# Cross-attention and a quantised linear layer: the mask added by TensorE, one exponential over the tile, VectorE subtracts maxima and sums

## The edit

TensorE opens the scores' bank with a bf16 product of the identity and a prepared tile `shut`, which holds -3.0e38 where the mask is 0 and 0 elsewhere; the score products add onto it. VectorE finds the maxima and subtracts them in the bank. ScalarE does one exponential over 128 x 512 in place of eight with a bias and an accumulated sum each. VectorE makes the sums with a reduction ahead of the reciprocal. The order of the steps on every engine stays as it is.

```diff
--- before.py
+++ after.py
@@ -123,8 +123,9 @@
         PH, PL = sb("PH", [128, 512], F32R), sb("PL", [128, 512], F32R)
         VH, VL = sb("VH", [128, 2, TILES, 256], F32R), sb("VL", [128, 2, TILES, 256], F32R)
         AH, AL = sb("AH", [128, 2, 8, 2, SEQ], F32R), sb("AL", [128, 2, 8, 2, SEQ], F32R)
-        raw_mask, mk = sb("raw_mask", [128, TILES * 128], I32), sb("mk", [128, TILES * 128], F32)
+        raw_mask, shut = sb("raw_mask", [128, TILES * 128], I32), sb("shut", [128, 2, TILES * 128], BF16)
         ident, zeros = sb("ident", [128, 128], F32), sb("zeros", [128, 128], BF16)
+        ident16 = sb("ident16", [128, 128], BF16)
 
         fk = sb("fk", [128, FFN_TILES, EMB], F32)
         qa, qb = sb("qa", [128, EMB], F32), sb("qb", [128, 2, EMB], F32)
@@ -163,8 +164,8 @@
 
         v_zero, v_const, v_pos, v_stat, v_xn, v_fn = (sem(n) for n in ("v_zero", "v_const", "v_pos", "v_stat", "v_xn", "v_fn"))
         v_xl, v_cl, v_qc, v_kc, v_ol, v_mk = (sem(n) for n in ("v_xl", "v_cl", "v_qc", "v_kc", "v_ol", "v_mk"))
-        v_sm, v_mx, v_ri, v_pn, v_pl, v_vl, v_al = (sem(n) for n in (
-            "v_sm", "v_mx", "v_ri", "v_pn", "v_pl", "v_vl", "v_al"))
+        v_i16, v_mx, v_sb, v_sum, v_ri, v_pn, v_pl, v_vl, v_al = (sem(n) for n in (
+            "v_i16", "v_mx", "v_sb", "v_sum", "v_ri", "v_pn", "v_pl", "v_vl", "v_al"))
         v_ql, v_ul, v_qz, v_ac, v_fl, v_y = sem("v_ql"), sem("v_ul"), sem("v_qz"), sem("v_ac"), sem("v_fl"), sem("v_y")
 
         g_ql, g_kl, g_ul, g_qs, g_qr, g_ks, g_kr = (sem(n) for n in (
@@ -376,6 +377,10 @@
 
                 if g:
                     pe.wait_ge(v_pl, g)
+                else:
+                    pe.wait_ge(v_i16, 1)
+                    pe.wait_ge(v_mk, 2)
+                pe.matmul(pS[:, :], ident16[:, :], shut[:, :, :].rearrange("p h n -> p (h n)"), start=True, stop=False)
                 for t in range(TILES):
                     for hp in range(2):
                         for b in range(2):
@@ -383,7 +388,8 @@
                             made = pe.matmul(
                                 pS[:, at:at + 64],
                                 qT[:, g % 2, 2 * t + b, 2 * hp:2 * hp + 2].rearrange("p h q -> p (h q)"),
-                                kT[:, g % 2, 128 * t + 64 * b:128 * t + 64 * b + 64], start=True, stop=True)
+                                kT[:, g % 2, 128 * t + 64 * b:128 * t + 64 * b + 64], start=False,
+                                stop=(t, hp, b) == (TILES - 1, 1, 1))
                 made.then_inc(e_s, 1)
 
             def turn_probs(g):
@@ -617,12 +623,8 @@
                 act.copy(kx[64:128, g % 2], pKV[0:64, 0:TOKENS]).then_inc(a_kx, 1)
 
             def exponentials(g):
-                act.wait_ge(v_mx, g + 1)
-                s8 = pS[:, :].rearrange("p (a k) -> p a k", a=8)
-                for a in range(8):
-                    made = act.activation(s8[:, a], s8[:, a], ACT.Exp, bias=nmx[:, a:a + 1],
-                                          accum_out=rsum[:, a:a + 1])
-                made.then_inc(a_ex, 1)
+                act.wait_ge(v_sb, g + 1)
+                act.activation(pS[:, :], pS[:, :], ACT.Exp).then_inc(a_ex, 1)
 
             def probs_high(g):
                 act.wait_ge(e_pt, g + 1)
@@ -790,23 +792,21 @@
                     dve.wait_ge(e_s, g - 1)
                 dve.tensor_tensor(kT[:, g % 2], pKV[:, 0:TOKENS], COS[:, :], ALU.mult).then_inc(v_kc, 1)
 
-            def mask_and_maximum(g):
+            def subtract_maximum(g):
                 dve.wait_ge(e_s, g + 1)
-                if g == 0:
-                    dve.wait_ge(v_mk, 1)
-                s3 = pS[:, :].rearrange("p (h n) -> p h n", h=2)
-                dve.scalar_tensor_tensor(s3, mk[:, :].unsqueeze(1).broadcast_to([128, 2, 256]), MASKED, s3,
-                                         ALU.mult, ALU.add).then_inc(v_sm, 1)
-                dve.wait_ge(v_sm, g + 1)
-                dve.tensor_reduce(nmx[:, :], pS[:, :].rearrange("p (a k) -> p a k", a=8), AX.X, ALU.max,
-                                  negate=True).then_inc(v_mx, 1)
+                s8 = pS[:, :].rearrange("p (a k) -> p a k", a=8)
+                dve.tensor_reduce(nmx[:, :], s8, AX.X, ALU.max, negate=True).then_inc(v_mx, 1)
+                dve.wait_ge(v_mx, g + 1)
+                dve.tensor_tensor(s8, s8, nmx[:, :].unsqueeze(2).broadcast_to([128, 8, 64]), ALU.add).then_inc(v_sb, 1)
 
             def probabilities(g):
                 dve.wait_ge(a_ex, g + 1)
+                s8 = pS[:, :].rearrange("p (a k) -> p a k", a=8)
+                dve.tensor_reduce(rsum[:, :], s8, AX.X, ALU.add).then_inc(v_sum, 1)
+                dve.wait_ge(v_sum, g + 1)
                 dve.reciprocal(rinv[:, :], rsum[:, :]).then_inc(v_ri, 1)
                 dve.wait_ge(v_ri, g + 1)
-                dve.tensor_tensor(probs[:, :].rearrange("p (a k) -> p a k", a=8),
-                                  pS[:, :].rearrange("p (a k) -> p a k", a=8),
+                dve.tensor_tensor(probs[:, :].rearrange("p (a k) -> p a k", a=8), s8,
                                   rinv[:, :].unsqueeze(2).broadcast_to([128, 8, 64]), ALU.mult).then_inc(v_pn, 1)
 
             def probs_low(g):
@@ -948,12 +948,15 @@
             q_low(3)
             key_cos(1)
             dve.wait_ge(d_mask, 16)
-            dve.tensor_scalar(mk[:, :], raw_mask[:, :], 0.0, None, ALU.is_equal).then_inc(v_mk, 1)
+            for h in range(2):
+                dve.tensor_scalar(shut[:, h], raw_mask[:, :], 0.0, MASKED, ALU.is_equal, ALU.mult).then_inc(v_mk, 1)
+            dve.wait_ge(d_eye, 16)
+            dve.tensor_copy(ident16[:, :], ident[:, :]).then_inc(v_i16, 1)
             query_cos(2)
             q_low(4)
             values_low(0)
             query_cos(3)
-            mask_and_maximum(0)
+            subtract_maximum(0)
             quantise_some(0, 1)
             v_low(1)
             query_cos(4)
@@ -966,7 +969,7 @@
             o_low(1)
             values_low(1)
             quantise_some(4, 5)
-            mask_and_maximum(1)
+            subtract_maximum(1)
             out_low(0)
             key_cos(3)
             quantise_some(5, 8)
@@ -982,7 +985,7 @@
                 late = QUANT_DONE[m + 1] - QUANT_AT_END[m]
                 if g < GROUPS:
                     query_cos(2 * g)
-                mask_and_maximum(m)
+                subtract_maximum(m)
                 if g == GROUPS:
                     out_low(m - 1)
                 quantise_some(QUANT_DONE[m], by_exp)
```

## The computation

```python
q = rope(layernorm(x) @ Wq)              # 32 heads of 128
k = rope(ctx @ Wk)                       # 8 heads, each used by 4 query heads
v = ctx @ Wv
scores = einsum('bhqd,bhkd->bhqk', q, k) / sqrt(128)
scores = where(mask == 0, -1e9, scores)  # int mask, 64 x 64 for each sequence
attn = softmax(scores, axis=-1)
x = x + einsum('bhqk,bhkd->bhqd', attn, v) @ Wo
# then: x = x + layernorm(x) @ dequantised(quantised(kernel)) + bias
```

## The kernel as it stood

| what | value |
|---|---|
| median of 3 runs | 197.42 us (197.2 to 197.85) |
| profiled execution, span of the slowest core | 195.7 us |
| TensorE matmuls busy | 166.4 us (85%) |
| VectorE busy | 164.0 us (84%), 226 instructions |
| GpSimd busy | 134.9 us (69%) |
| ScalarE busy | 106.3 us (54%), 255 instructions |
| chain that ended last, by engine | VectorE 44%, TensorE 28%, GpSimd 10%, issue 6%, ScalarE 6%, DMA 4% |
| masking, `pS<-mk,pS` on VectorE (L798) | 8 of 688 ns |

### Its profile

How to read it: one execution, slowest core, us unless ns; L and a number is a source line. 1 busy time by engine, 2 the same in 40 slices (tenths; PEclk the granted TensorE clock), 3 DMA queues, 4 the chain that set the end, 5 groups by cost and what they waited for, 6 DMA issues and landing times.

```text
span 195.7 us, 3121 instructions; the slowest of 8 cores (191.5 to 195.7 us)
## 1 busy us (share of the span) xinstructions
PE 166.4 (85%) x1160; PEld 151.2 (77%) x1160; DVE 164.0 (84%) x226; ACT 106.3 (54%) x255; POOL 134.9 (69%) x101
## 2 busy tenths in 40 slices
PE   7369999997982997999839996996849999699984
PEld 8269999996852986898738975895748897577973
DVE  1575468979899899999999999999998769995764
ACT  2174977597850756642677549370573547554220
POOL 0643399999999699784488998972387253964070
PEclk9957999999798599999999999999966999969999
DMA  5899999999105032253041910040000500030003
GB/s 136 269 317 325 336 347 321 328 337 298 41 13 203 0 111 59 101 214 107 3 161 32 254 41 0 20 194 3 0 2 0 212 6 0 0 104 3 3 0 107
DMA packets 8030, 24.51 MB, mean 125 GB/s; under 512 B 1040, under 2 KB 1552, under 8 KB 7888
## 3 DMA queue, kind: packets, MB, share of 16 engines
q1 hardware_dynamic: 7632, 23.99, 37.4%
q0 software_dynamic: 96, 0.26, 0.5%
q10 hardware_dynamic: 288, 0.07, 0.2%
HBM read 23.79 MB, written 0.52 MB: 124 GB/s over the span
## 4 chain that ended last, share of the span: by engine, by line
DVE 44%; PE 28%; POOL 10%; issue 6%; ACT 6%; DMA 4%; SPq 0%; DVEq 0%; ACTq 0%
PE pO L427 6%; DVE qb L873 6%; DVE OL L832 6%; DVE qb L869 5%; POOL qT L1060 4%; DMA QR<-wq 4%; POOL qx L1055 3%; PE pS L383 3%; PE pQ L343 3%; DVE qT L781 3%; DVE qb L863 2%; DVE qb L877 2%; DVE qa L865 2%; DVE qb L867 2%; DVE nmx L801 2%
## 5 line engine op out<-in xcount | busy, mean ns | idle before, releaser
L1055 POOL TENSOR_TENSOR qx<-qx,SIN 128x512 f32<-128x512 f32 x16 | 23.8, 1489 | 25.3 <-ACT qx L610 25.3
L300 PE MATMUL pQ<-XH,QH 128*128 128x256 f32 x120 | 35.7, 297 | 0.0
L301 PE MATMUL pQ<-XL,QH 128*128 128x256 f32 x120 | 35.0, 292 | 0.0
L302 PE MATMUL pQ<-XH,QL 128*128 128x256 f32 x120 | 35.0, 291 | 0.0
L1060 POOL TENSOR_TENSOR qT<-qT,qx 128x256 f32<-128x256 f32 x32 | 32.8, 1045 | 1.3
L1034 POOL TENSOR_TENSOR QL<-QR,QH 128x1024 fp32r<-128x1024 f32 x11 | 28.8, 2614 | 1.8 <-ACT QH L578 1.8
L300 PEld LDWEIGHTS pQ<-XH,QH 128*128 128x128 f32 x120 | 24.0, 200 | 0.7 <-issue 0.2
L427 PE MATMUL pO<-OH,AH 128*128 128x512 f32 x56 | 24.3, 434 | 0.0
L301 PEld LDWEIGHTS pQ<-XL,QH 128*128 128x128 f32 x120 | 24.1, 201 | 0.2
L302 PEld LDWEIGHTS pQ<-XH,QL 128*128 128x128 f32 x120 | 24.1, 201 | 0.0
L623 ACT ACTIVATE pS<-pS,nmx 128x64 f32<-128x64 f32 x64 | 18.4, 291 | 9.9 <-DVE nmx L801 9.9
(11 more groups left out here) (160 smaller groups left out, 440.8 us busy)
## 6 DMA issues: line engine op xcount, KB each, us to landing
QR<-wq SPq DMA_DIRECT2D x16, 512.0 KB, 8.2
OR<-wo SPq DMA_DIRECT2D x16, 512.0 KB, 4.8
KR<-wk SPq DMA_DIRECT2D x8, 256.0 KB, 8.8
UR<-wv SPq DMA_DIRECT2D x4, 512.0 KB, 9.0
fk<-fkT SPq DMA_DIRECT2D x1, 1024.0 KB, 12.2
acc<-x SPq DMA_DIRECT2D x2, 256.0 KB, 3.9
CR<-ctxT SPq DMA_DIRECT2D x1, 512.0 KB, 8.2
bias<-fbias SPq DMA_DIRECT2D x1, 256.0 KB, 13.7
```

The lines of the kernel that those rows point to most:

```text
L300: pe.matmul(dst, lh, rh, start=k == 0, stop=False)
L301: pe.matmul(dst, lh, rl, start=False, stop=False)
L302: made = pe.matmul(dst, ll, rh, start=False, stop=k == last)
L1055: pool.tensor_tensor(x3, x3, SIN[:, :].unsqueeze(1).broadcast_to([128, 2, TOKENS]), ALU.mult).then_inc(g_qs, 1)
```

## Timing with the edit

New time over old: 1.0396, so slower.

The changed kernel takes 205.36 us (median of 4 runs, 203.66 to 205.97) against 197.38 us before: a ratio of 1.0396, 95% interval 1.0365 to 1.0427. It is 8 us slower; the forecast was 201.0 us.

The account below looks back on a forecast made before the run. VectorE was taken to set the time from about 50 to 145 us. The terms summed as 197.4 + 3.7 - 0.2 + 0.7 - 0.6 = 201.0 us, with a range of 199.2 to 202.4 us.

Parts of the forecast that it names:

- The shorter exponential pays almost nothing: On ScalarE, one exponential of about 0.6 us replaces eight; VectorE waited for them only once, so 0.2 us is gained.
- The reduction costs 0.73 us a group, in five groups, less 0.2 us: On VectorE, the new sums lie on the chain in five groups: 3.7 us, less the 0.2 us wait for exponentials.
- The subtraction costs what the masking did: On VectorE, the subtraction replaces the masking at the same size and about the same 0.69 us.
- The opening matmul costs 0.7 us and the start gives 0.6 us back: On TensorE, up to 0.3 us shows in about three groups, 0.7 us; in group 0 ScalarE's chain gives back perhaps 0.6 us.
- In groups 6 and 7 TensorE, or the exchange of queries, sets the end: In the last two groups VectorE's sums are off the chain, so no reduction cost was counted there.
- The way to the other side: ScalarE's freed 2 us a group advance casts and exchanges, VectorE's 0.7 us vanish in waits: 195.5 us; faster, chance 0.07.

## Looking back

### Why the prediction was wrong

The main cause of the 8 us is the reduction of the sums on VectorE, 0.68 us in each of eight groups, though it is only 5.4 us long: without it the changed kernel takes 0.9981 of the time before, and put alone into the kernel before it brings a ratio of 1.0271, 5.3 us. The rest, about 2.4 us, goes with the shorter exponential, which costs where the sums are there: with the exponential split in eight again the changed kernel is at 1.0275. By place, on the median core of one execution, some 3.4 us of the loss have come by the last group's scores. The other 4.4 us arise in the last stretch, where VectorE, put late, runs its quantisation steps beside GpSimd's subtractions of output weights: with the last three of those subtractions cut to 8 of 512 columns the changed kernel is at 1.0059, while the same cut in the kernel before gives 0.9986.

Point by point:

- **The shorter exponential pays almost nothing, as VectorE hardly waits for it.** The premise was right: 0.58 us was measured against an estimate of 0.6 us, and VectorE's only wait for the eight was 0.2 us. But ScalarE's speed was not free of consequence. ScalarE's next step, the cast of the last output weights, came earlier, GpSimd's subtraction behind it started at 180.96 us, and VectorE's last quantisation step, started at 181.07 us, took 2.81 us in place of 0.69 us. With the exponential split in eight again, the changed kernel falls from 1.0396 to 1.0275.
- **The reduction costs 0.73 us a group, in five groups, less 0.2 us.** The price was right and the total near, the count of groups was not borne out. The measured distance from its start to the next instruction is 0.71 us, and the start of the last group's scores moved from 166.3 to 169.65 us (median of the cores), 3.4 us, where the sum had 3.7 - 0.2 + 0.7 - 0.6 = 3.6 us. But with the reduction put alone into the kernel before, the masking of groups 0 to 6 starts later by -0.3, -0.1, -0.2, 0.6, 1.8, 2.3 and 3.6 us (medians of eight cores): the sums of the first two groups cost nothing and those of the next four 0.5 to 1.3 us each. What makes them more than 0.73 us was not looked into, so it is partly luck that five times 0.73 us came near.
- **The subtraction costs what the masking did.** Right: 699 ns against 688 ns.
- **The opening matmul costs 0.7 us and the start gives 0.6 us back.** Net, this held: all of the change but the sums measures 0.9981 (0.9946 to 1.0015). The two were not measured apart; where the opening matmul shows on a chain, ahead of the last scores of the changed kernel with less of GpSimd's work, it is 0.39 us.
- **In groups 6 and 7 TensorE, or the exchange of queries, sets the end.** This is the step that failed: the sum had nothing for VectorE's delay behind the last group's scores, and 4.4 us were measured there. In the kernel before there was a slack of 1.1 us on the slowest core (the last probabilities were done at 177.08 us, TensorE came for them at 178.16 us), and the step holds only if the steps on VectorE ahead of them keep their length. They did not. From the division of group 6 to that of group 7 VectorE took 12.67 us before (163.72 to 176.39) and 17.46 us after (167.30 to 184.76). Up to the low part of the probabilities that is 0.6 us more (an output weight's subtraction, 1.22 to 2.17 us, less a wait), over the four quantisation steps 1.5 us (5.89 to 7.39 us), and from the maxima to the division 2.65 us (2.1 us of it the last step, 0.7 us the new reduction). TensorE, which had waited for nobody between its last scores and these probabilities, now waited 3.2 us for VectorE's low part of the values and 0.9 us for the probabilities.
- **Why VectorE came late against GpSimd.** In group 6 the sums stand behind the products of the queries with the cosines, which release ScalarE and GpSimd. So the sums delay VectorE's own steps, but not GpSimd's: the four steps start 1.2 us ahead of GpSimd's subtractions in place of 2.55 us. Of these 1.3 us the reduction itself is 0.7 us; the rest is VectorE's subtraction of an output weight ahead of the four steps, which now starts 0.2 us inside a product of GpSimd's and takes 2.17 us in place of 1.22 us. That a delay of all engines alike would have left the steps as they were is argued, not measured.
- **The way to the other side**, in which ScalarE's freed time brings casts forward, named the right movement with the wrong sign: an earlier cast released GpSimd into VectorE's way.

The direction was right and the size was not: forecast 3.6 us, measured 8 us.

### What to carry to other kernels

Before adding an instruction to an engine that shares something with another, look at what follows it, not only at whether it is on the path: list the other engine's long instructions in the next stretch and ask which of them the delayed steps will now meet. Slack read from the old trace holds only while the durations ahead of it hold, and a duration that varies in the old trace (here 0.68 to 2.73 us for one and the same instruction) is the sign that it will not. A faster step off the path is a change of timing for all that it releases, and can cost.

### What the runs showed of the hardware

One VectorE instruction form, 128 x 512 float32 with both inputs in SBUF, took 0.68 us with GpSimd idle, about 1.1 us beside GpSimd's products of 128 x 256, and 2.75 us when it started 0.6 us inside one of GpSimd's subtractions of 128 x 1024; VectorE's maxima, subtraction and sums on the scores' PSUM bank kept their 0.67 to 0.70 us throughout. With the last three of GpSimd's subtractions cut in the changed kernel, TensorE was granted the full clock in a window (168 to 178 us) where the kernel before had 0.83, and did 24 products in 5.54 us in place of 7.15 us: a delay ahead of it came back in part. What decides the clock stays open. In the changed kernel itself TensorE waited 3.2 us for VectorE in the middle of these products, and the granted clock was 1.00 up to 180 us and 0.50, the lower of its two levels, from 182 to 184 us, behind that wait.
